# Output product of the attention in two halves, the first ahead of the transposes, in another accumulator bank

## The chip, the cores and the metric

The kernel runs on the 8 cores of one Trainium2 chip. The cores don't talk to each other: each has one of the 8 sequences of the batch and all weights, and all run the same program. The metric is the time in microseconds of the slowest core; the median of three runs is 837.57 us, from 836.94 to 838.21.

## What is computed

For every sequence (256 tokens of width 128) a stack of six layers, a memory scan over the 256 tokens, and the same stack again:

```python
x = x + 0.5 * ffn_ref(layernorm(x), ...)
x = x + attn_ref(layernorm(x), ...)          # the scan, 256 dependent steps
x = x + 0.5 * ffn_ref(layernorm(x), ...)

# ffn_ref, DEPTH = 6, HEADS = 16, DIM_HEAD = 64, WINDOW = 32
for i in range(DEPTH):
    x = attn_layer(shift_tokens(x), Wqkv[i], q_scale[i], k_scale[i], Wo[i]) + x
    x = ffn_layer(shift_tokens(x), ln_g[i], ...) + x

def attn_layer(x, Wqkv, qs, ksc, Wo):
    q, k, v = split(x @ Wqkv)                # each [tokens, 1024]
    q, k = rotary(l2norm(q) * qs), rotary(l2norm(k) * ksc)
    out = local_attention(q, k, v)           # softmax over 32 + 32 keys, 16 heads
    return out.reshape(b, n, 1024) @ Wo      # the product that the change moves
```

## The kernel before

Each layer's 256 tokens are cut into two halves of 128, so a stack is 12 streams, numbered s. The streams pass through three stations in turn: projection (p), attention (a) and feed-forward (f). The engines' programs are written out by hand, slot by slot. In slot n, stream n is at attention, n-1 at feed-forward and n+1 at projection, and each engine's instructions for the three are mixed in a fixed order. There are 11 slots in a stack in which both attention and projection run (22 in all); in one more slot per stack attention runs without a projection (`alone` is 1), and there TensorE is fed with dummy products from `keep_clock` (L318) where it would wait.

Every engine works its own list in order, and semaphores tie the lists together: `f_full`, `ot_done` and so on. A wait stands in front of the instruction behind it, and holds all that is queued after it on that engine. `count(per, s, k)` is the value that a semaphore has once stream s has made its k-th increment.

The 16 heads are 8 pairs, in two groups u = 0 and 1 of four pairs. The steps of TensorE that matter here, in their order in a slot:

- `attend(a, u)`, L1021, the values weighted by the probabilities, into `bank_o`.
- `out_T(a, 0)`, L1032: four transposes of group 0's result into `bank_t`; then `project(p, 5)`, L951, the last part of the projections, into a `bank_p`; then `out_T(a, 1)`, the same for group 1 into `bank_m`. `turn_bank` is `[bank_t, bank_m]`. ScalarE copies each of them into `oT` (`out_out`, L1206), which increments `ot_done`.
- `transpose_qk(p, n)`, L966, n from 0 to 3: four transposes each of the rotated queries and keys (`turned`), into a `bank_p`; ScalarE copies them out (`qk_out`, L1185). For n = 0 it waits until ScalarE has copied the last projection (`fill`, L1154, `v_rows`).
- `out_product(a)`, L1042: eight products of 128 x 128 x 128 that add up in the first 128 columns of `bank_m`. VectorE adds the residual to it (`residual`, L1375 and L1376, into `fs`).
- `means(a, 0)` and `means(a, 1)`, L1053: the layer norm's two products, each waiting for another engine. The reciprocal deviation comes from ScalarE (L1211, L1215, L1218); VectorE then makes `fn` (L1382, L1387), which `hidden`, L1062, needs in the next slot.

On GpSimd `turn` (L1488) adds up the rotated parts, and `norm_keys` (L1494) scales the keys; `transpose_qk(p, 3)` waits for the second `norm_keys`, which waits for ScalarE's `norms(p, 1)` (L1167, L1170). On ScalarE the order at this place is `out_out(a, 0)`, `norms(p, 0)`, `fill(p, 5)`, `out_out(a, 1)`, `qk_out(p, 0)`, `norms(p, 1)`, `qk_out(p, 1)`, `ffn_square(a)`.

Of the kernel before, what the change touches and what calls it, by code (L numbers as in the profile page):

```python
# [22 lines left out]
HALF = 128  # L23
# [3 lines left out]
PAIRS = HEADS // 2  # L27
GROUP_PAIRS = PAIRS // GROUPS
# [59 lines left out]
def wait(engine, sem, value):  # L88

    if value > 0:  # L90
        engine.wait_ge(sem, value)


def count(per, stream, k):

    return per * stream + k + 1
# [6 lines left out]
def build(nc, xT, w_qkv, w_o, w_1, w_2, smalls, scales, mem_w, consts, out, stacks=STACKS):  # L103
    ctx = ExitStack()
    with ctx:
        def sb(name, shape, dt=F32):
            return ctx.enter_context(nc.sbuf_tensor(name, shape, dt))

        def ps(name, cols):
            return ctx.enter_context(nc.psum_tensor(name, [128, cols], F32))  # L110

        def sem(name):
            return ctx.enter_context(nc.semaphore(name))
# [24 lines left out]
        wo = sb("wo", [128, 2, PAIRS, DIM])  # L138
# [7 lines left out]
        xs = sb("xs", [128, SEQ + 1])  # L146
        fs = sb("fs", [128, SEQ + 1])
# [7 lines left out]
        def act_sb(name, shape):  # L155
            return stack_memory.enter_context(nc.sbuf_tensor(name, shape, F32))
# [15 lines left out]
        oT = act_sb("oT", [128, 2, PAIRS, HALF])  # L172
# [29 lines left out]
        def mid_buffers():  # L202
# [41 lines left out]
        bank_t = ps("bank_t", 512)  # L244
        bank_m = ps("bank_m", 512)
# [10 lines left out]
        s_full, pt_full, o_full, ot_full, f_full = sem("s_full"), sem("pt_full"), sem("o_full"), sem("ot_full"), sem("f_full")  # L256
# [3 lines left out]
        prob_done, pt_done, ot_done = sem("prob_done"), sem("pt_done"), sem("ot_done")  # L260
# [5 lines left out]
        fs_done, fm_done, fn_done, hid_done = (  # L266
            sem("fs_done"), sem("fm_done"), sem("fn_done"), sem("hid_done"))
        x_ready, setup, mask_cast, skip_added = sem("x_ready"), sem("setup"), sem("mask_cast"), sem("skip_added")
# [49 lines left out]
        def keep_clock(pe, n, out):  # L318

            for _ in range(n):  # L320
                pe.matmul(out, identb[:, :], mask[:, 0, :], start=True, stop=True)

        SPARE_MID, SPARE_STACK = bank_o[0][:, 0:256], bank_p[0][:, 0:256]
# [470 lines left out]
        def mid_end_pe(pe):  # L794

            pe.matmul(bank_s[0][:, 0:SEQ], g.m[:, :], g.qT[:, :], start=True, stop=True).then_inc(fin_pe, 1)
            keep_clock(pe, 3, SPARE_MID)
            pe.wait_ge(fin_act, 1)
            pe.matmul(bank_s[1][:, 0:SEQ], wout_T, g.mem_T[:, :], start=True, stop=True).then_inc(fin_pe, 1)
# [14 lines left out]
        def stage_streams(stack, slot):  # L814

            first, end = stack * STREAMS, (stack + 1) * STREAMS
            inside = [n if first <= n < end else None for n in (slot, slot - 1, slot + 1)]
            return inside

        def slots(stack):  # L820
            return range(stack * STREAMS - 1, (stack + 1) * STREAMS + 1)

        def place(s):

            return s // HALVES, (s // HALVES) % 2, s % HALVES
# [86 lines left out]
        def _(pe):  # L912
            def layer_norm(stack):

                if stack == 0:
                    pe.wait_ge(x_in, 16)
                    pe.wait_ge(const_in, 16)
                else:
                    pe.wait_ge(fin_dve, 1)
                pe.matmul(bank_m[:, 0:SEQ], center_w, (skip if stack else x)[:, :], start=True, stop=True).then_inc(pro_pe, 1)  # L920
                if stack:
                    keep_clock(pe, 6, SPARE_MID)
                else:
                    pe.wait_ge(setup, 1)
                    warm_up(pe, 6)
                pe.wait_ge(pro_act, 3 * stack + 1)
                pe.matmul(bank_m[:, SEQ:2 * SEQ], mean_w, pro[:, 0, :], start=True, stop=True).then_inc(pro_pe, 1)
                if stack == 0:
                    warm_up(pe, 12)
# [67 lines left out]
            def probs_T(s, u):  # L997
                pe.wait_ge(prob_done, count(2, s, u))

                wait(pe, ot_done, count(2, s - 1, u))  # L1000
                if u:
                    wait(pe, x_ready, 2 * s)
                for c in range(GROUP_PAIRS):
                    last = pe.transpose(turn_bank[u][:, 128 * c:128 * c + 128], prob[:, u, 128 * c:128 * c + 128], ident)  # L1004
                last.then_inc(pt_full, 1)
# [26 lines left out]
                    last = pe.transpose(turn_bank[u][:, 128 * c:128 * c + 128], o[:, u, 128 * c:128 * c + 128], ident)  # L1032
                last.then_inc(ot_full, 1)

            def out_product(s):
                layer, p, j = place(s)
                if j == 0:
                    pe.wait_ge(wo_in[p], 16 * (layer // 2 + 1))
                pe.wait_ge(ot_done, count(2, s, 1))
                wait(pe, x_ready, 2 * s)  # L1040
                for c in range(PAIRS):
                    last = pe.matmul(bank_m[:, 0:HALF], wo[:, p, c, :], oT[:, s % 2, c, :], start=(c == 0), stop=(c == PAIRS - 1))  # L1042
                last.then_inc(f_full, 1)

            def means(s, step):
                _, _, j = place(s)
# [27 lines left out]
            for stack in range(stacks):  # L1074
                if stack:
                    mid_start_pe(pe)
                    scan_pe(pe)
                    mid_end_pe(pe)
                layer_norm(stack)
                if stack == 0:  # L1080
                    pe.wait_ge(setup, 6)
                if stack:
                    keep_clock(pe, 18, SPARE_MID)
                for slot in slots(stack):
                    a, f, p = stage_streams(stack, slot)
                    alone = 0 if p is not None else 1
                    if a is not None:
                        scores(a, 0)
                    if f is not None:
                        hidden(f)  # L1090
                    if a is not None:
                        scores(a, 1)
                    if f is not None:
                        keep_clock(pe, 6 * alone * (a is None), SPARE_STACK)
                        ffn_out(f)
                    if a is not None:
                        probs_T(a, 0)
                        keep_clock(pe, 10 * alone, SPARE_STACK)
                    if p is not None:
                        project(p, 0)  # L1100
                        project(p, 1)
                    if a is not None:
                        attend(a, 0)
                        keep_clock(pe, 6 * alone, SPARE_STACK)
                        probs_T(a, 1)
                    if p is not None:
                        project(p, 2)
                        project(p, 3)
                        project(p, 4)
                    if a is not None:  # L1110
                        attend(a, 1)
                        out_T(a, 0)
                    if p is not None:
                        project(p, 5)
                    if a is not None:
                        out_T(a, 1)
                        keep_clock(pe, 8 * alone, SPARE_STACK)
                    if p is not None:
                        transpose_qk(p, 0)
                    if a is not None:  # L1120
                        out_product(a)
                    if p is not None:
                        transpose_qk(p, 1)
                        transpose_qk(p, 2)
                    if a is not None:
                        keep_clock(pe, 7 * alone, SPARE_STACK)
                        means(a, 0)
                        keep_clock(pe, 5 * alone, SPARE_STACK)
                        means(a, 1)
                        keep_clock(pe, 12 * alone, SPARE_STACK)  # L1130
                    if p is not None:
                        transpose_qk(p, 3)
# [145 lines left out]
        def _(dve):  # L1278
# [91 lines left out]
            def residual(s):  # L1370

                _, _, j = place(s)
                t = HALF * j
                dve.wait_ge(f_full, count(4, s, 0))
                dve.tensor_tensor(fs[0:64, t:t + HALF], xs[0:64, t:t + HALF], bank_m[0:64, 0:HALF], ALU.add).then_inc(fs_done, 1)  # L1375
                dve.tensor_tensor(fs[64:128, t + 1:t + HALF + 1], xs[64:128, t + 1:t + HALF + 1], bank_m[64:128, 0:HALF], ALU.add)\  # L1376
                    .then_inc(fs_done, 1)

            def normalize(s):
# [31 lines left out]
            for stack in range(stacks):  # L1411
# [4 lines left out]
                for slot in slots(stack):  # L1416
                    a, f, p = stage_streams(stack, slot)
# [41 lines left out]
                    if a is not None:  # L1459
                        residual(a)  # L1460
# [100 lines left out]
```

## Time and profile before

| | us |
|---|---|
| median of three runs | 837.57 |
| the profiled execution, slowest core | 839.16 |
| its span from first to last instruction (core 4) | 837.3 |
| spans of the eight cores | 830.7 to 837.3 |
| the scan's products (L655), start of the first and the last | 288.8 and 566.2 |
| a slot with attention and projection | 19.7 |

The two stacks lie at both ends of the span, with the scan between them. An instruction's row gives its start, its duration, the engine, the source line and the tiles written and read; a bracket behind it is the time in which the engine sat idle just before, with what ended it. TensorE's products are pipelined: the row of a group of four reaches to the end of the last one, some tenths of a microsecond after the next group could begin. An fp32 product of 128 columns is two records. The DMA that a wait names need not be the one waited for, when a semaphore had long passed the value.

### The profile page before, as it was taken

What the parts mean: (1) busy time and instruction counts of PE and PEld (TensorE: products, weight loads), DVE (VectorE), ACT (ScalarE), POOL (GpSimd) and SP (SyncE); (2) the same over time, 40 slices, a digit from 0 to 9 for tenths busy, and PEclk for the clock granted to TensorE, in tenths of its full rate; (3) what the DMA queues carried; (4) which work ended last, traced back from release to release, by engine and by line L of the source; (5) the groups of instructions that cost most, each with busy time, mean ns of one, the idle gap of its engine ahead of it and who ended that gap; (6) DMA issues with size and microseconds to landing.
All of it is one profiled execution on the core that took longest, in us unless ns stands there. A gap on an engine that the chain in (4) does not pass through costs nothing.

```text
span 837.3 us, 24472 instructions; the slowest of 8 cores (830.7 to 837.3 us)
## 1 busy us (share of the span) xinstructions
PE 733.7 (88%) x9157; PEld 522.4 (62%) x9157; DVE 598.0 (71%) x2134; ACT 517.0 (62%) x1244; POOL 343.5 (41%) x615
## 2 busy tenths in 40 slices
PE   6899999899998788888888888889799999899997
PEld 3466666666666466666666666664466666666666
DVE  4576667777772688888888888883577767767773
ACT  3577777777773644444444444443477777777773
POOL 2454544445455732233233222221444545444440
PEclk9799999999999855555555555556899999999999
DMA  5735453535360000000000000000344453535220
GB/s 145 200 104 133 126 146 98 139 102 145 96 175 31 1 0 1 1 0 2 1 1 0 2 0 1 1 1 6 78 110 130 108 148 97 162 98 138 73 57 9
DMA packets 45599, 59.96 MB, mean 72 GB/s; under 512 B 9004, under 2 KB 27560, under 8 KB 45480
## 3 DMA queue, kind: packets, MB, share of 16 engines
q1 hardware_dynamic: 45480, 58.38, 26.0%
q8 instruction: 73, 1.20, 0.6%
q14 instruction: 46, 0.38, 0.2%
HBM read 34.26 MB, written 0.13 MB: 41 GB/s over the span
## 4 chain that ended last, share of the span: by engine, by line
PE 37%; DVE 22%; ACT 19%; issue 12%; SPq 5%; POOL 4%; DMA 2%; ACTq 0%; DVEq 0%; POOLq 0%
PE bank_p L951 6%; DVE poly L538 6%; PE bank_m L1042 5%; SPq L867 5%; PE bank_o L655 5%; PE bank_p L966 4%; DVE res L570 4%; DVE cap L597 3%; ACT L1273 3%; ACT res L678 3%; ACT v_rows L1154 3%; DVE bank_o L531 3%; PE bank_o L1021 2%; PE bank_m L1053 2%; PE bank_t L1004 2%
## 5 line engine op out<-in xcount | busy, mean ns | idle before, releaser
L655 PE MATMUL bank_o<-terms,ones 128*128 128x40 f32 x512 | 165.4, 424 | 35.2 <-POOL terms L773 25.4
L655 PEld LDWEIGHTS bank_o<-terms,ones 128*128 128x128 f32 x512 | 128.1, 311 | 86.7 <-POOL terms L773 61.6
L1488 POOL TENSOR_TENSOR turned<-prod 128x512 f32<-128x512 f32 x96 | 120.4, 1274 | 51.5 <-DVE prod L1324 51.5
L773 POOL TENSOR_TENSOR terms<-fac 128x20 f32<-128x20 f32 x254 | 56.9, 224 | 178.3 <-DVE fac L542 177.1
L951 PE MATMUL bank_p<-wqkv,xs 128*128 128x512 f32 x240 | 123.6, 629 | 5.4 <-DVE prod L1324 3.5
L685 ACT ACTIVATE w_rows<-cap,res 128x20 f32<-128x20 f32 x256 | 80.0, 312 | 71.4 <-DVE cap L597 70.1
L1482 POOL TENSOR_TENSOR diff<-diff,rnorm 128x512 f32<-128x512 f32 x48 | 50.1, 1044 | 135.5 <-DVE diff L1352 135.5
L678 ACT ACTIVATE res<-res 128x1 f32<-128x1 f32 x256 | 51.9, 203 | 78.4 <-DVE res L570 78.4
L1320 DVE TENSOR_TENSOR prod<-bank_p,rots 128x512 f32<-128x512 f32 x96 | 65.6, 683 | 33.0 <-ACT sq L1162 32.7
L1494 POOL TENSOR_TENSOR turned<-turned,rnorm 128x512 f32<-128x512 f32 x48 | 50.1, 1044 | 71.4 <-ACT rnorm L1170 67.7
L951 PEld LDWEIGHTS bank_p<-wqkv,xs 128*128 128x128 f32 x240 | 42.8, 195 | 51.0 <-issue 28.9
L1162 ACT ACTIVATE sq<-bank_p 128x512 f32<-128x512 f32 x96 | 56.8, 592 | 26.4 <-PE bank_p L951 23.8
L538 DVE TENSOR_TENSOR_SCAN poly<-w_rows,bank_o 128x40 f32<-128x40 f32 x256 | 60.4, 236 | 8.8
L966 PE MATMUL bank_p<-const,turned 128*128 128x128 f32 x384 | 56.5, 282 | 10.4 <-ACT v_rows L1154 7.1
L1324 DVE TENSOR_TENSOR prod<-bank_p,rots 128x512 f32<-128x512 f32 x96 | 65.2, 679 | 0.0
L597 DVE TENSOR_TENSOR_SCAN cap<-res 128x2 f32<-128x2 f32 x255 | 50.7, 199 | 19.0 <-ACT res L678 0.3
L1332 DVE TENSOR_REDUCE ssq<-sq 128x8 f32<-128x512 f32 x96 | 61.7, 665 | 0.0
L1021 PEld LDWEIGHTS bank_o<-v,probT 64*32 64x32 f32 x3072 | 33.8, 106 | 37.5 <-issue 35.7
L966 PEld LDWEIGHTS bank_p<-const,turned 128*128 128x128 f32 x384 | 43.9, 144 | 18.3 <-ACT v_rows L1154 13.9
L570 DVE TENSOR_TENSOR_SCAN res<-w_rows,poly 128x10 f32<-128x10 f32 x256 | 45.6, 178 | 8.9
L1042 PE MATMUL bank_m<-oT,wo 128*128 128x128 f32 x384 | 48.8, 280 | 0.0
L531 DVE TENSOR_TENSOR bank_o<-res,carry 128x4 f32<-128x4 f32 x256 | 41.9, 164 | 9.0 <-PE bank_o L655 8.3
(230 smaller groups left out, 1385.5 us busy)
## 6 DMA issues: line engine op xcount, KB each, us to landing
v<-v_rows SPq DMA_DIRECT2D x360, 65.0 KB
wqkv<-in_w_qkv SPq DMA_DIRECT2D x36, 512.0 KB, 4.7
wo<-in_w_o SPq DMA_DIRECT2D x12, 512.0 KB, 5.9
w<-in_w SPq DMA_DIRECT2D x12, 341.0 KB
scale_in<-in_scales SPq DMA_DIRECT2D x12, 128.0 KB, 3.5
w<-in_w SPq DMA_DIRECT2D x12, 128.0 KB
const<-in_consts SPq DMA_DIRECT2D x2, 256.0 KB, 8.2
w<-in_w SPq DMA_DIRECT2D x12, 42.5 KB
```

Of the source, the lines that this page charges most:

```text
L531: dve.tensor_tensor(bank_o[t % 2][:, BY_CARRY:BY_CARRY + 32].rearrange("p (a b) -> p a b", b=16)[:, :, 0:8:4], g.res[:, (t - 1) % 4, U_AT: ...
L538: dve.tensor_tensor_scan(g.poly[:, t % 2, :], w_row, bank_o[t % 2][:, 0:ROW], 0.0, ALU.mult, ALU.add).then_inc(scan_ready, 1)
L570: dve.tensor_tensor_scan(now[:, RESULT_AT:], w_row[:, 0:RESULTS], g.poly[:, t % 2, SLOTS - 1:ROW:SLOTS], 0.0, ALU.mult, ALU.add).then_inc( ...
L597: dve.tensor_tensor_scan(g.cap[:, :], now[:, ONE_AT:TWICE_P + 1:TWICE_P - ONE_AT], now[:, ROOT_AT:X_AT + 1:X_AT - ROOT_AT], HUGE, ALU.mult ...
L655: pe.matmul(bank_o[t % 2][:, 0:ROW], g.ones[:, :], g.terms[:, t, :], start=True, stop=True).then_inc(coef_full, 1)
L678: act.activation(now[:, ROOT_AT:ROOT_AT + 1], now[:, TAU_AT:TAU_AT + 1], ACT.Sqrt).then_inc(root_done, 1)
L685: act.activation(g.w_rows[:, t % (2 * STEPS), :].rearrange("p (a b) -> p a b", b=SLOTS)[:, :, 1:3], g.cap[:, 1:2].unsqueeze(2).to_broadcas ...
L951: pe.matmul(fill_bank[i][:, :], xs[:, HALF * j:HALF * j + HALF], wqkv[:, p, at:at + GROUP], start=True, stop=True).then_inc(proj_full, 1)
L966: last = pe.transpose(bank_p[n % 2][:, 128 * c:128 * c + 128], turned[:, n, 128 * c:128 * c + 128], ident)
L1042: last = pe.matmul(bank_m[:, 0:HALF], wo[:, p, c, :], oT[:, s % 2, c, :], start=(c == 0), stop=(c == PAIRS - 1))
L1320: dve.tensor_tensor(prod[:, n % 2, 0, :].rearrange("p (h d) -> p h d", d=HEAD_DIM), bank, c_table, ALU.mult).then_inc(prod_done, 1)
L1488: pool.tensor_tensor(turned[:, n, :], prod[:, n % 2, 0, :], prod[:, n % 2, 1, :], ALU.add).then_inc(turned_done, 1)
```

## The change

`out_product` gets an argument u and does four of the eight products. The first half waits only for group 0's `ot_done` and stands right behind `out_T(a, 1)`; the second half stands where the whole one stood. Both add up in `bank_t` instead of `bank_m`, and the wait for `x_ready` goes. `probs_T(s, 0)`, which writes `bank_t` next, waits in addition for `fs_done` of the stream before, the second residual addition. In the slots without a projection the eight dummy products behind `out_T(a, 1)` become four, behind the first half.

```diff
@@ probs_T
                 if u:
                     wait(pe, x_ready, 2 * s)
+                else:
+                    wait(pe, fs_done, count(2, s - 1, 1))
@@
-            def out_product(s):
+            def out_product(s, u):
                 layer, p, j = place(s)
-                if j == 0:
+                if j == 0 and u == 0:
                     pe.wait_ge(wo_in[p], 16 * (layer // 2 + 1))
-                pe.wait_ge(ot_done, count(2, s, 1))
-                wait(pe, x_ready, 2 * s)
-                for c in range(PAIRS):
-                    last = pe.matmul(bank_m[:, 0:HALF], wo[:, p, c, :], oT[:, s % 2, c, :], start=(c == 0), stop=(c == PAIRS - 1))
-                last.then_inc(f_full, 1)
+                pe.wait_ge(ot_done, count(2, s, u))
+                for c in range(GROUP_PAIRS * u, GROUP_PAIRS * (u + 1)):
+                    last = pe.matmul(bank_t[:, 0:HALF], wo[:, p, c, :], oT[:, s % 2, c, :], start=(c == 0), stop=(c == PAIRS - 1))
+                if u:
+                    last.then_inc(f_full, 1)
@@ the order of a slot
                         out_T(a, 1)
-                        keep_clock(pe, 8 * alone, SPARE_STACK)
+                        out_product(a, 0)
+                        keep_clock(pe, 4 * alone, SPARE_STACK)
                     if p is not None:
                         transpose_qk(p, 0)
                     if a is not None:
-                        out_product(a)
+                        out_product(a, 1)
@@ residual
-                dve.tensor_tensor(fs[0:64, t:t + HALF], xs[0:64, t:t + HALF], bank_m[0:64, 0:HALF], ALU.add).then_inc(fs_done, 1)
-                dve.tensor_tensor(fs[64:128, t + 1:t + HALF + 1], xs[64:128, t + 1:t + HALF + 1], bank_m[64:128, 0:HALF], ALU.add)\
+                dve.tensor_tensor(fs[0:64, t:t + HALF], xs[0:64, t:t + HALF], bank_t[0:64, 0:HALF], ALU.add).then_inc(fs_done, 1)
+                dve.tensor_tensor(fs[64:128, t + 1:t + HALF + 1], xs[64:128, t + 1:t + HALF + 1], bank_t[64:128, 0:HALF], ALU.add)\
```

TensorE's list in a slot with attention and projection, from the second group's turns to the layer norm, before (L1032 is `out_T`, L966 `transpose_qk`, L1042 the output product, L1053 the means):

```order
L1032 MATMUL bank_m<-const,o 128x128 [waits o_done]
L1032 MATMUL bank_m<-const,o 128x128 x3
L966 MATMUL bank_p<-const,turned 128x128 [waits turned_done,v_done]
L966 MATMUL bank_p<-const,turned 128x128 x3
L1042 MATMUL bank_m<-oT,wo 128x128 [waits x_ready,ot_done]
L1042 MATMUL bank_m<-oT,wo 128x128 x7
L966 MATMUL bank_p<-const,turned 128x128 [waits kn_done,prod_done]
L966 MATMUL bank_p<-const,turned 128x128 x3
L966 MATMUL bank_p<-const,turned 128x128 [waits turned_done,qk_done]
L966 MATMUL bank_p<-const,turned 128x128 x3
L1053 MATMUL bank_m<-fs,const 128x128 [waits fs_done]
```

The same place of the same engine after; the source lines behind the added wait are two higher, and the product is L1043:

```order
L1034 MATMUL bank_m<-const,o 128x128 [waits o_done]
L1034 MATMUL bank_m<-const,o 128x128 x3
L1043 MATMUL bank_t<-oT,wo 128x128 [waits ot_done]
L1043 MATMUL bank_t<-oT,wo 128x128 x3
L966 MATMUL bank_p<-const,turned 128x128 [waits turned_done,v_done]
L966 MATMUL bank_p<-const,turned 128x128 x3
L1043 MATMUL bank_t<-oT,wo 128x128 [waits ot_done]
L1043 MATMUL bank_t<-oT,wo 128x128 x3
L966 MATMUL bank_p<-const,turned 128x128 [waits kn_done,prod_done]
L966 MATMUL bank_p<-const,turned 128x128 x3
L966 MATMUL bank_p<-const,turned 128x128 [waits turned_done,qk_done]
L966 MATMUL bank_p<-const,turned 128x128 x3
```

Four of the eight products have moved ahead of the first group of `transpose_qk`; nothing else on TensorE has changed places, and the lists of the other engines keep their order.

In a slot without a projection TensorE's list, before (L321 are the dummy products):

```order
L1032 MATMUL bank_m<-const,o 128x128 [waits o_done]
L1032 MATMUL bank_m<-const,o 128x128 x3
L321 MATMUL bank_p<-mask,identb 128x256 x8
L1042 MATMUL bank_m<-oT,wo 128x128 [waits x_ready,ot_done]
L1042 MATMUL bank_m<-oT,wo 128x128 x7
L321 MATMUL bank_p<-mask,identb 128x256 x7
```

After:

```order
L1034 MATMUL bank_m<-const,o 128x128 [waits o_done]
L1034 MATMUL bank_m<-const,o 128x128 x3
L1043 MATMUL bank_t<-oT,wo 128x128 [waits ot_done]
L1043 MATMUL bank_t<-oT,wo 128x128 x3
L321 MATMUL bank_p<-mask,identb 128x256 x4
L1043 MATMUL bank_t<-oT,wo 128x128 [waits ot_done]
L1043 MATMUL bank_t<-oT,wo 128x128 x3
L321 MATMUL bank_p<-mask,identb 128x256 x7
```

The dummies between the turns and the second half of the product are four in place of eight, and the first half stands ahead of them.

## Rows read from the trace of the kernel before

**Rows 1.** The page: busy time and share by engine.

```profile
PE 733.7 (88%) x9157; PEld 522.4 (62%) x9157; DVE 598.0 (71%) x2134; ACT 517.0 (62%) x1244; POOL 343.5 (41%) x615
```

**Rows 2.** Busy time by stretch, with the granted TensorE clock (PEclk).

```profile
core 4: us, PE busy (x) PEld busy (x) DVE busy (x) ACT busy (x) POOL busy (x), PEclk, DMA share, GB/s
102.20:121.90 19.70, 18.11 (x340) 12.72 (x340) 14.38 (x32) 15.36 (x29) 9.15 (x10) 1.00 0.50 134
257.80:259.00 1.20, 1.20 (x6) 1.00 (x6) 0.04 (x1) 0.60 (x1) 1.20 (x4) 0.50 0.00 0
```

**Rows 3.** The chain that ended last, one slot of it: start, duration, what.

```profile
138.24 1.20 DMA v<-v_rows
139.44 0.60 ACT v_rows L1154
...
140.09 0.66 PE bank_p L966 x4
140.74 1.88 PE bank_m L1042 x16
142.63 0.87 PE bank_p L966 x8
```

**Rows 4.** Who waited for whom: in total, times, longest.

```profile
PE bank_p L966 <- ACT v_rows L1154: 7.1, 24, 0.7
```

**Rows 5.** Instructions in order of time, the same slot: start, duration, engine, line.

```profile
138.25 0.60 ACT L1206 ACTIVATE oT<-bank_t 128x512 f32<-128x512 f32 x1 [0.20 <-PE bank_t L1032]
138.27 1.13 PE L951 MATMUL bank_p<-wqkv,xs 128*128 128x512 f32 x2
...
139.24 0.60 PE L1032 MATMUL bank_m<-const,o 128*128 128x128 f32 x4
...
139.93 0.59 ACT L1206 ACTIVATE oT<-bank_m 128x512 f32<-128x512 f32 x1
140.09 0.66 PE L966 MATMUL bank_p<-const,turned 128*128 128x128 f32 x4 [0.25 <-ACT v_rows L1154]
...
140.57 1.86 PEld L1042 LDWEIGHTS bank_m<-oT,wo 128*128 128x128 f32 x16
140.58 2.05 PE L1042 MATMUL bank_m<-oT,wo 128*128 128x128 f32 x16
140.78 0.60 ACT L1185 ACTIVATE q<-bank_p 128x512 f32<-128x512 f32 x1 [0.26 <-PE bank_p L966]
...
141.95 0.31 ACT L1170 ACTIVATE rnorm<-nlog,const 128x16 f32<-128x16 f32 x1
...
142.66 0.28 DVE L1375 TENSOR_TENSOR fs<-xs,bank_m 64x128 f32<-64x128 f32 x1 [0.99 <-PE bank_m L1042]
...
143.01 1.04 POOL L1494 TENSOR_TENSOR turned<-turned,rnorm 128x512 f32<-128x512 f32 x1
...
143.10 0.60 ACT L1185 ACTIVATE k<-bank_p 128x512 f32<-128x512 f32 x1 [0.84 <-PE bank_p L966]
...
144.39 0.47 PEld L966 LDWEIGHTS bank_p<-const,turned 128*128 128x128 f32 x4
```

**Rows 6.** The same view: the start of its slot, and the slot after.

```profile
126.53 0.90 PE L1062 MATMUL bank_o<-fn,w 128*128 128x128 f32 x6 [0.37 <-DVE fn L1387]
...
159.53 0.60 PE L1032 MATMUL bank_m<-const,o 128*128 128x128 f32 x4
...
160.45 0.66 PE L966 MATMUL bank_p<-const,turned 128*128 128x128 f32 x4 [0.32 <-ACT v_rows L1154]
```

**Rows 7.** The slots without a projection, the same view: the second stack's.

```profile
823.92 1.04 PE L321 MATMUL bank_p<-mask,identb 128*128 128x256 bf16 x8
824.12 0.60 ACT L1206 ACTIVATE oT<-bank_m 128x512 f32<-128x512 f32 x1 [0.50 <-PE bank_m L1032]
824.79 2.03 PE L1042 MATMUL bank_m<-oT,wo 128*128 128x128 f32 x16
```

## The prediction, made before the changed kernel ran

> **What bounds the kernel now.** The page comes first: TensorE is busy for 88% of the span, VectorE for 71%, ScalarE for 62% [rows 1]. A share alone says little here, so next the busy times of one slot: of 19.7 us TensorE works 18.11, all of it at the full granted clock, 2.4 GHz [rows 2]. Then the chain of waits for one slot [rows 3]. The reader is to see that it runs through ScalarE's copy of the last projection (`v_rows`, L1154), the first four transposes of `transpose_qk`, the whole output product and the next eight transposes, one behind the other. The chain puts a DMA ahead of `v_rows`. I don't believe that link: the wait is for the copies of the stream before, which landed long ago, and the projection ends at 138.27 + 1.13 = 139.40 [rows 5], just before the copy starts at 139.44. So what is behind it is TensorE again.
>
> In the instructions in order of time, TensorE finishes the second group's turns, then waits for `v_rows` and only then transposes [rows 5]. That wait comes 24 times, 7.1 us in all [rows 4]; 22 of them are slots with attention and projection. The four products that need only group 0's turned result could run in it: that result was copied out by 138.25 + 0.60 = 138.85 [rows 5].
>
> **How large the hole is.** A row's duration holds the pipeline's tail, so I go from start to start. Eight transposes take 0.87 in the chain [rows 3], 0.109 each; four take 0.44. The turns start at 139.24, so TensorE could take the next group at 139.68, and takes it at 140.09: 0.41 us. In the slot after it is 160.45 - 159.53 - 0.44 = 0.48 [rows 6]. The mean idle time in the group of waits, 7.1/24 = 0.30, plus the hidden tail, 0.41 - 0.25 = 0.16, gives 0.46, but two of the 24 waits stand in slots without attention, and the longest is 0.7. I take 0.42.
>
> **The change, part by part.**
>
> The products themselves: eight before and eight after, 16 records in 1.88 us [rows 3], 0.118 each; half of them is 0.94. The first half now starts at about 139.68 and ends at 140.62. `v_rows` is done by 139.44 + 0.60 = 140.04, so `transpose_qk(p, 0)` follows without a wait until 141.06, and the second half until 142.00. It needs `ot_done` of group 1, at 139.93 + 0.59 = 140.52: also no wait. Before, what follows the product could start at 140.58 + 1.88 = 142.46.
>
> The seams: before, TensorE went from transposes to products once, now twice, and back to transposes once more as well. Into the product the row shows 0.05: four transposes ahead of it take 140.58 - 140.09 = 0.49 instead of 0.44 [rows 5]. Out of it I see none, since the product's 1.88 is just 16 products. So the slot gains the hole less one seam, 0.42 - 0.05 = 0.37: **22 x 0.37 = 8.1 us.** Bounds for one slot: 0.20, if the two new seams cost 0.11 each, twice what is seen, and 0.48, the hole of [rows 6] with free seams.
>
> The Trainium skill bears on the seams, in "TensorE: Matmul & The Clock Gate", section "Part 3: Packing small matmuls": a weight load overlaps running matmuls only when it goes to other rows of the array. Here every load fills all of them. By that rule a seam would show a load by itself.
>
> The row speaks otherwise: the product's weights begin to load at 140.57, while the transposes' row lasts until 140.75, and 16 loads of 1.86 us go along with 16 products in 1.88 [rows 5, 3]. So the forecast stays with the row, and exposed loads become a rival.
>
> What is behind the product. `residual` on VectorE has been idle for 0.99 when it starts [rows 5], so it moves up with the product. Then the means, ScalarE's square, logarithm and exponential, `fn`, and in the next slot `hidden`, which TensorE waits 0.37 for [rows 6]: all are in series, so the whole 0.37 gets through to where the next slot begins. The layer-norm chain passes it on to the projections of that slot, and these to its attention.
>
> What gets later. The first turned queries leave TensorE 0.94 later relative to the turns, 0.53 to 0.6 later on the clock of this slot, since the hole was there: ScalarE starts `qk_out(p, 0)` at about 141.36 instead of 140.78. Behind it in ScalarE's queue stand `norms(p, 1)`, `qk_out(p, 1)` and `ffn_square`. ScalarE idled from 141.38 to 141.70 ahead of the norms, so they slip by 0.28: `rnorm` ends at 142.54 instead of 142.26 [rows 5]. GpSimd doesn't take it up before 143.01, so that is free. `qk_out(p, 1)` should start at 143.10 - 0.37 = 142.73; ScalarE is free at 142.54. Free too, with 0.2 to spare.
>
> GpSimd's key scaling ends at 143.01 + 1.04 = 144.05, and does not move within the slot. `transpose_qk(p, 3)` loads its weights at 144.39 [rows 5]. It can gain 0.30 at most; the missing 0.07 is covered by TensorE's 0.37 of idle time ahead of `hidden` [rows 6]. Without that cover the slot gains 0.30.
>
> The wait on `fs_done` in `probs_T(s, 0)`: behind it are the probabilities' transposes and the projections. TensorE has waited for that same value at `means(s - 1, 0)`, so it costs nothing. The removed wait on `x_ready` had long been met. Other bank, same readers: VectorE reads the sum in `bank_t` while TensorE writes a `bank_p`, as before. No DMA moves.
>
> The two slots without a projection: before, eight dummies lie between turns and product, from 823.92 to 824.79, 0.109 each [rows 7]. Four fewer ahead of the product's end save 4 x 0.109 = 0.43. The second half can't start before `ot_done` at 824.12 + 0.60 = 824.72; it would start at about 825.3, so it doesn't wait. In the first stack's such slot the clock is at half, 1.2 GHz, for a stretch at this place [rows 2], where four dummies are worth up to 0.85, but the products slow down as well. I take 0.43 for each: **0.9 us**, bounds 0.4 and 1.7.
>
> **Sum.** 8.1 + 0.9 = 9.0 us. The profiled execution took 839.16 us (span 837.3), which becomes 830.2. The median of the runs before is 837.57, 1.6 below that execution; against it the forecast is **828.6 us**. With the bounds, 22 x 0.20 + 0.4 = 4.8 and 22 x 0.48 + 1.7 = 12.3, the forecast's own extremes are 832.8 and 825.3.
>
> **The rivals.**
>
> *GpSimd or ScalarE holds part of it.* If the time ahead of `hidden` doesn't cover `transpose_qk(p, 3)`, scores and what VectorE makes of them start 0.07 late in each slot: 22 x 0.30 + 0.9 = 7.5, 830.1. If in addition the late queries push `qk_out(p, 1)` by 0.1, 22 x 0.20 + 0.9 = 5.3, 832.3. For it: margins of 0.07 and 0.2 are thin. Against it: both come out positive. Chance 0.16.
>
> *Exposed weight loads at the seams.* A product's load is 1.86/16 = 0.116 in a stream, a transpose's 0.47/4 = 0.117 [rows 5]. If both come bare, the slot gains 0.42 - 0.23 = 0.19, 22 x 0.19 + 0.9 = 5.1: 832.5. For it: nothing in the rows; against it: the load that starts under the transposes. Chance 0.10.
>
> That is the rival which the Trainium skill's rule on overlapping weight loads, in "TensorE: Matmul & The Clock Gate", Part 3, would make of this place.
>
> *The hole comes back.* The wait for `v_rows` goes, but another that was hidden under it takes its place: `means(p)` waiting for VectorE, or `transpose_qk(p, 1)` for ScalarE. Only the slots without a projection gain: 836.7. Against it: VectorE and ScalarE idle 0.99 and 0.84 at this place [rows 5]. Chance 0.05. That the two halves don't overlap the wait at all (the first half too late, because `out_out(a, 0)` is) would give the same; the result is there 0.8 us early, so this is within that 0.05.
>
> *Slower: the split product drains TensorE at each seam.* Where groups of another kind meet, TensorE may run empty before it goes on; in this trace a group that starts on an empty engine shows 0.25 idle and 0.16 of tail [rows 5], 0.41. Two seams of that size are 0.82 - 0.42 = 0.40 lost per slot, 22 x 0.40 - 0.9 = 7.9: 845.5. It decides from 0.23 per seam on. The one seam of this kind that is there costs 0.05, so the chance is 0.06.
>
> **How the numbers follow.** Forecast 0.63, ScalarE or GpSimd 0.16, loads 0.10, hole comes back 0.05, slower 0.06. The measurement of this kernel tells about 0.2%, 1.7 us, from no change. Faster by more: 0.63 + 0.16 + 0.10 = 0.89, less 0.02 for larger misses of the same kinds, 0.87; within: 0.05 + 0.02 = 0.07; slower 0.06. The range: the forecast reaches down to 825.3, though the mean hole of 0.48 isn't likely in every slot (0.42 + 1.7 gives 826.6); upwards 832.5 takes in two rivals, and 1 us is added for their own spread. 826.3 to 833.5 leaves out the last two cases and the extremes.
>
> **What would show it.** In the profile after: four products (8 records) between the turns and the first group of `transpose_qk`, start to start 0.94; the wait of L966 for L1154 gone, except in the two slots without attention; from the turns' start to the second half's end about 2.8 us instead of 3.2; slots of 19.3 us instead of 19.7; GpSimd as the releaser of `transpose_qk(p, 3)`, with waits below 0.1. The prediction is wrong if the seams show gaps over 0.1, if ScalarE's square starts late behind `qk_out(p, 1)`, or if slots get shorter by less than 0.3 with the wait gone.

## The result, and the profile after

| | median, us | ratio to before (95%) |
|---|---|---|
| before | 837.89 | |
| changed kernel | 829.20 | 0.9891 (0.9865 to 0.9917) |
| the same kernel in a later comparison | 828.62, beside 839.69 | 0.9864 (0.9844 to 0.9885) |

The forecast was 828.6 us, in a range of 826.3 to 833.5. The time came out as forecast, but not for all of the stated reasons: the change is worth more in a slot than was worked out, and two things take part of it away again. The ratios leave out executions in which one half of the chip ran disturbed; so a ratio and a quotient of two medians differ a little.

The profiled execution took 830.39 us. The page, busy time by engine:

```profile
span 828.6 us, 24444 instructions; the slowest of 8 cores (818.0 to 828.6 us)
PE 728.2 (88%) x9149; PEld 520.3 (63%) x9149; DVE 604.8 (73%) x2134; ACT 515.4 (62%) x1244; POOL 343.0 (41%) x615
```

TensorE has the same share as in [rows 1], so the share tells nothing here. Only the waits and the order of time show what happened. The changed kernel's instructions in order of time, in the slot that [rows 5] show of before (start, duration, engine, line; in brackets the idle time ahead and what ended it):

```profile
136.37 0.48 PEld L1034 LDWEIGHTS bank_m<-const,o 128*128 128x128 f32 x4 [0.54 <-DVE o L1369]
136.49 0.60 PE L1034 MATMUL bank_m<-const,o 128*128 128x128 f32 x4
...
136.82 0.97 PEld L1043 LDWEIGHTS bank_t<-oT,wo 128*128 128x128 f32 x8
...
136.93 1.06 PE L1043 MATMUL bank_t<-oT,wo 128*128 128x128 f32 x8
137.19 0.59 ACT L1209 ACTIVATE oT<-bank_m 128x512 f32<-128x512 f32 x1
...
137.71 0.47 PEld L966 LDWEIGHTS bank_p<-const,turned 128*128 128x128 f32 x4
137.82 0.60 PE L966 MATMUL bank_p<-const,turned 128*128 128x128 f32 x4
138.15 0.97 PEld L1043 LDWEIGHTS bank_t<-oT,wo 128*128 128x128 f32 x8
138.26 1.06 PE L1043 MATMUL bank_t<-oT,wo 128*128 128x128 f32 x8
...
139.04 0.91 PEld L966 LDWEIGHTS bank_p<-const,turned 128*128 128x128 f32 x8
...
139.79 0.60 ACT L1188 ACTIVATE k<-bank_p 128x512 f32<-128x512 f32 x1 [0.26 <-PE bank_p L966]
...
140.27 1.04 POOL L1497 TENSOR_TENSOR turned<-turned,rnorm 128x512 f32<-128x512 f32 x1
...
141.43 0.42 PEld L966 LDWEIGHTS bank_p<-const,turned 128*128 128x128 f32 x4 [0.27 <-ACT q L1188]
...
142.86 0.93 PE L1064 MATMUL bank_o<-fn,w 128*128 128x128 f32 x6
```

Read TensorE's weight loads (PEld, the row that loads the fixed operand of the matmuls), since these wait first. They follow one another at 136.37, 136.82, 137.71, 138.15 and 139.04: turns, first half, transposes, second half, next transposes, with no hole and no seam. From the turns' loads to those behind the product it is 139.04 - 136.37 = 2.67 us. In the kernel before it was 142.35 - 139.11 = 3.24, by these two rows of its slot, which [rows 5] leave out:

```profile
139.11 0.49 PEld L1032 LDWEIGHTS bank_m<-const,o 128*128 128x128 f32 x4 [0.54 <-DVE o L1366]
...
142.35 0.91 PEld L966 LDWEIGHTS bank_p<-const,turned 128*128 128x128 f32 x8
```

**So the slot gained 0.57 us there, not 0.37.** Slots without a stall or a late engine take 19.11 to 19.17 us from turns to turns, against 19.67 to 19.76. The 0.57 also reaches the next slot: `hidden` (L1064 here) starts 142.86 - 136.37 = 6.49 us after the turns' loads, and in the kernel before 146.17 - 139.11 = 7.06:

```profile
146.17 0.93 PE L1062 MATMUL bank_o<-fn,w 128*128 128x128 f32 x6 [0.19 <-DVE fn L1387]
```

The waits, in total, times, longest:

```profile
PE bank_p L966 <- POOL turned L1497: 7.3, 11, 2.0
PE bank_s L991 <- DVE diff L1355: 5.9, 15, 1.7
PE bank_o L1023 <- issue: 3.6, 4, 1.5
PE bank_s L991 <- issue: 3.0, 5, 1.3
PE bank_p L966 <- ACT v_rows L1157: 1.4, 2, 0.7
```

The wait of [rows 4] is left only in the two slots without attention. Others have grown. One is TensorE's for GpSimd: 7.3 us on this core, of which 3.1 stood in the kernel before (two waits). It stands ahead of `transpose_qk(p, 3)`, here in a slot of the second stack:

```profile
601.74 0.48 PEld L1034 LDWEIGHTS bank_m<-const,o 128*128 128x128 f32 x4 [0.54 <-DVE o L1369]
...
605.93 1.04 POOL L1497 TENSOR_TENSOR turned<-turned,rnorm 128x512 f32<-128x512 f32 x1
...
606.24 0.49 PE L1055 MATMUL bank_m<-fq,const 128*128 128x128 f32 x2 [0.37 <-ACT fq L1214]
...
607.12 0.63 PE L966 MATMUL bank_p<-const,turned 128*128 128x128 f32 x4 [0.39 <-POOL turned L1497]
...
608.46 0.93 PE L1064 MATMUL bank_o<-fn,w 128*128 128x128 f32 x6
```

The keys are scaled at 605.93 + 1.04 = 606.97, and TensorE, which could have gone on at about 606.5, shows 0.39 of idle time. The slot shown first depends on GpSimd too: its scaling ends at 140.27 + 1.04 = 141.31, and the last transposes load at 141.43. But there it ends 4.94 us after the turns' loads, as in the kernel before (144.05 - 139.11), and the idle time ahead of `hidden` covers that. In this slot it ends 606.97 - 601.74 = 5.23 after them, and `hidden` starts at 6.72 instead of 6.49. Such slots, if nothing else holds them, take about 19.35. TensorE's wait for VectorE's `diff` (5.9 us, 3.3 in the kernel before) grows along with this one: it falls back to 3.3 when GpSimd is out of the way, as shown further down.

Another has no releaser ("issue") and stands mostly inside the groups of small products. One of the longer ones:

```profile
629.35 0.79 PE L991 MATMUL bank_s<-k,q 64*32 64x32 f32 x58 [0.18 <-DVE diff L1355]
...
631.42 0.31 PE L991 MATMUL bank_s<-k,q 64*32 64x64 f32 x6 [1.28 <-issue]
```

58 of the 64 products run, and the last six come 1.28 us later though no semaphore lies between them. Averaged over the cores and without the scan, all idle times of TensorE without a releaser come to 2.6 us per core in the kernel before and 5.1 in this one. Those inside the small products alone (L991 and L1023) rise from 0.8 to 3.5.

In the slot without a projection, here the second stack's, the dummies between the halves are four, and the stretch from the turns to what follows the product is 817.98 - 815.26 = 2.72 us; before it was 826.66 - 823.43 = 3.23:

```profile
815.26 0.66 PE L1034 MATMUL bank_m<-const,o 128*128 128x128 f32 x4 [0.44 <-DVE o L1369]
815.76 1.06 PE L1043 MATMUL bank_t<-oT,wo 128*128 128x128 f32 x8
816.65 0.60 PE L321 MATMUL bank_p<-mask,identb 128*128 128x256 bf16 x4
817.09 1.06 PE L1043 MATMUL bank_t<-oT,wo 128*128 128x128 f32 x8
817.98 0.93 PE L321 MATMUL bank_p<-mask,identb 128*128 128x256 bf16 x7
```

22 slots of 0.57 and two of 0.51 are 13.6 us. Measured are 9 to 11 (9.1 and 11.4 by the two ratios). So some 2 to 4.5 us are given back, and the experiments had two questions: what makes 0.57 out of 0.37, and where the rest goes.

### The profile page after: what moved, and what is told of

It is laid out like the page before. It is cut to its first block, busy times and chain, and to the rows that moved or that the text cites. A ratio compares the mean times of both kernels' runs of the same rounds, so it can differ in the third digit from the quotient of the medians.

```text
span 828.6 us, 24444 instructions; the slowest of 8 cores (818.0 to 828.6 us)
## 1 busy us (share of the span) xinstructions
PE 728.2 (88%) x9149; PEld 520.3 (63%) x9149; DVE 604.8 (73%) x2134; ACT 515.4 (62%) x1244; POOL 343.0 (41%) x615
## 4 chain that ended last, share of the span: by engine, by line
issue 31%; DVE 22%; POOL 22%; PE 17%; ACT 7%; DMA 1%; POOLq 0%; SPq 0%; DVEq 0%; ACTq 0%
POOL turned L1491 12%; DVE poly L538 6%; PE bank_o L655 5%; POOL diff L1485 4%; DVE res L570 4%; DVE cap L597 4%; ACT res L678 3%; DVE bank_o L531 3%; PE bank_p L951 2%; POOL turned L1497 2%; DVE fac L542 2%; PE bank_s L621 2%; PE bank_p L621 2%; POOL rots L1477 1%; PE bank_t L1043 1%
## 5 line engine op out<-in xcount | busy, mean ns | idle before, releaser
L966 PE MATMUL bank_p<-const,turned 128*128 128x128 f32 x384 | 54.9, 276 | 10.5 <-POOL turned L1497 7.3
L1023 PEld LDWEIGHTS bank_o<-v,probT 64*32 64x32 f32 x3072 | 34.2, 107 | 42.2 <-issue 40.4
L966 PEld LDWEIGHTS bank_p<-const,turned 128*128 128x128 f32 x384 | 43.1, 141 | 16.6 <-ACT q L1188 11.4
L991 PE MATMUL bank_s<-k,q 64*32 64x64 f32 (+1 forms) x3072 | 42.7, 224 | 10.0 <-DVE diff L1355 5.9
L1043 PE MATMUL bank_t<-oT,wo 128*128 128x128 f32 x384 | 50.8, 275 | 0.0
```

What stands on the lines that cost most here:

```text
L966: last = pe.transpose(bank_p[n % 2][:, 128 * c:128 * c + 128], turned[:, n, 128 * c:128 * c + 128], ident)
```

## The experiments

Each kernel ran in five rounds beside the kernel before. Gains in us below are the ratio's, at a time before of 839.

**The order undone.**

```diff
                         out_T(a, 1)
-                        out_product(a, 0)
-                        keep_clock(pe, 4 * alone, SPARE_STACK)
+                        keep_clock(pe, 8 * alone, SPARE_STACK)
                     if p is not None:
                         transpose_qk(p, 0)
                     if a is not None:
+                        out_product(a, 0)
                         out_product(a, 1)
```

> The changed kernel with its order undone: both halves of the product stand behind the first transposes again, with eight dummy products in the slots without a projection; the other bank (bank_t), the wait on fs_done and the dropped wait on x_ready stay. Theory (the gain is the hole ahead of the first transposes, filled with four products): 837.9 us within 1, slots of 19.7 us, TensorE waits for v_rows 24 times, 7 us in all. Rival (the bank or the changed waits bring it): 829 to 832 us with the hole still there.

Measured: 836.63 us, ratio 0.9976 (0.9962 to 0.9991). The hole is back, 7.1 us in 24 waits. But the kernel is 2 us faster than before, and its slots take 19.57 to 19.65. The expectation missed those 2 us, 0.1 per slot. TensorE's weight loads in one slot:

```profile
137.95 0.49 PEld L1034 LDWEIGHTS bank_m<-const,o 128*128 128x128 f32 x4 [0.54 <-DVE o L1369]
...
138.93 0.42 PEld L966 LDWEIGHTS bank_p<-const,turned 128*128 128x128 f32 x4 [0.49 <-ACT v_rows L1157]
...
139.31 1.87 PEld L1043 LDWEIGHTS bank_t<-oT,wo 128*128 128x128 f32 x16
...
141.10 0.91 PEld L966 LDWEIGHTS bank_p<-const,turned 128*128 128x128 f32 x8
```

From the transposes' loads to the product's it is 0.38, against 140.57 - 140.09 = 0.48 in [rows 5]. What still differs from the kernel before is the bank with its guards (the wait on `fs_done` added, that on `x_ready` dropped), and that the product's first half no longer waits for group 1's turned result.

**The same with the full wait put back.**

```diff
             def out_product(s, u):
-                pe.wait_ge(ot_done, count(2, s, u))
+                pe.wait_ge(ot_done, count(2, s, 1))
```

> The order-undone kernel (both halves behind the first transposes, in bank_t), and the first half waits for group 1's turned result too, as the whole product did. It tells what made that kernel 2 us faster than the kernel before. Theory (there the product waited 0.1 us for group 1's copy behind the transposes, hidden in what I took for a seam, and the split wait ends that): back to 838.5 us within 1, slots of 19.67 to 19.75, 0.48 us between the weight loads of L966 and of the product. Rival (the bank brings it): 836.6 within 1, slots of 19.6.

Measured: 839.25 us, ratio 1.0004 (0.9993 to 1.0016). The 0.48 is back:

```profile
140.20 0.48 PEld L1034 LDWEIGHTS bank_m<-const,o 128*128 128x128 f32 x4 [0.54 <-DVE o L1369]
141.18 0.42 PEld L966 LDWEIGHTS bank_p<-const,turned 128*128 128x128 f32 x4 [0.49 <-ACT v_rows L1157]
141.66 1.86 PEld L1043 LDWEIGHTS bank_t<-oT,wo 128*128 128x128 f32 x16
143.44 0.91 PEld L966 LDWEIGHTS bank_p<-const,turned 128*128 128x128 f32 x8
```

So the bank and its guards by themselves bring nothing. In the kernel before the product waited for group 1's copy, 140.52 in [rows 5], its loads starting at 140.57. A wait of 0.1 us that ends while the transposes still stream leaves no idle time in a TensorE row.

**Only the slots without a projection.**

```diff
+                        if alone:
-                        out_product(a, 0)
+                            out_product(a, 0)
                         keep_clock(pe, 4 * alone, SPARE_STACK)
                     if p is not None:
                         transpose_qk(p, 0)
                     if a is not None:
+                        if not alone:
+                            out_product(a, 0)
                         out_product(a, 1)
```

> The first half goes ahead only in the two slots without a projection, with four dummies; in the 22 others both halves stand behind the first transposes. Theory: 837.9 less the 0.9 us charged to these two slots, 837.0 within 1. Rival (much of the gain lies at the end of each stack, since in core 4's trace the stretch from the last turns of the first stack to the first ones of the second shrank from 350.5 to 348.3 us): 835 us or less.

Measured: 834.83 us, ratio 0.9960 (0.9945 to 0.9975). That is 3.4 us below the kernel before, and would look like the rival's. But 2.0 of it belong to the split wait, which this kernel has as well. The two slots bring what is left, 1.3 us by the two ratios, whose intervals overlap, and about 2 x 0.51 in the trace. The theory's number missed for that reason; its charge for the two slots was 0.9.

**More seams.**

```diff
-                        transpose_qk(p, 0)
+                        out_product(a, 0, (0, 1))
+                        transpose_qk(p, 0, (0, 1))
+                        out_product(a, 0, (2, 3))
+                        transpose_qk(p, 0, (2, 3))
```

> The changed kernel with two more seams in each of the 22 slots: two products, two transposes, two products, two transposes in place of four and four; the same work. Theory (a seam between products and transposes costs nothing, as weights load under the matmuls ahead): 829.2 us within 1. Rival (each seam shows a weight load, 0.12 us): 829.2 + 22 x 0.23 = 834.3. Rival (TensorE runs empty, 0.41 each): 847.

Measured: 829.19 us, ratio 0.9893 (0.9869 to 0.9917), the changed kernel's. Both rivals fall. The weight loads (L1049 is the product, L970 the transposes, L1039 the turns):

```profile
137.59 0.49 PEld L1039 LDWEIGHTS bank_m<-const,o 128*128 128x128 f32 x4 [0.54 <-DVE o L1381]
...
138.04 0.53 PEld L1049 LDWEIGHTS bank_t<-oT,wo 128*128 128x128 f32 x4
...
138.56 0.20 PEld L970 LDWEIGHTS bank_p<-const,turned 128*128 128x128 f32 x2
...
138.73 0.53 PEld L1049 LDWEIGHTS bank_t<-oT,wo 128*128 128x128 f32 x4
...
140.29 0.80 PEld L970 LDWEIGHTS bank_p<-const,turned 128*128 128x128 f32 x7
```

140.29 - 137.59 = 2.70 for the stretch that takes 2.67 with two seams fewer.

**One place further ahead.**

```diff
-                        out_T(a, 1)
                         out_product(a, 0)
+                        out_T(a, 1)
```

> The changed kernel with the first half one place further ahead, before group 1's turns instead of behind them. It fills no hole there, since TensorE goes from the last projection to these turns without one (136.48 to 136.49 in the changed kernel's trace), and pushes the turns and ScalarE's copy of them back by 0.9 us. Theory (what counts is the hole, not how early the product begins): the second half waits for group 1's copy, some 0.4 us in each of the 22 slots, so back to 836 us, from 834 to 839. Rival (the earlier the first half, the better): 829 us or less.

Measured: 840.54 us, ratio 0.9998 (0.9982 to 1.0014): nothing is left of the gain, more than was expected against it. Group 1's turns and ScalarE's copy of them come 0.9 later, so the product's second half, behind the transposes, now waits for that copy. In sum that wait is about as large as the one removed:

```profile
PE bank_t L1043 <- ACT oT L1209: 7.4, 26, 0.7
```

One of them in order of time; the four transposes ahead would let the product start after 0.44, and it starts 0.85 after them:

```profile
145.24 0.60 PE L966 MATMUL bank_p<-const,turned 128*128 128x128 f32 x4
146.09 1.16 PE L1043 MATMUL bank_t<-oT,wo 128*128 128x128 f32 x8 [0.25 <-ACT oT L1209]
```

**GpSimd out of the way**, in the changed kernel and in the one before. The third addition of turned parts moves ahead of the first key scaling, so the second scaling ends earlier. The edit is the same in both:

```diff
                         turn(p, 1)
+                        turn(p, 2)
                         norm_keys(p, 0)
-                        turn(p, 2)
                         turn(p, 3)
```

> The changed kernel, and on GpSimd turn(p, 2) changes places with norm_keys(p, 0), into time in which GpSimd is idle; the second norm_keys then ends some 0.7 us earlier. Theory (the changed kernel's TensorE now waits for GpSimd ahead of transpose_qk(p, 3), 7.3 us in 11 waits on core 4): these waits fall below 2 us, and the time to 826.5 us, from 825 to 828.5. Rival (this wait only takes the place of a later one, for VectorE's fn and the scores' maxima): waits gone, time 829 within 1.

> The kernel before with the same exchange on GpSimd. Theory: there transpose_qk(p, 3) had 0.3 us to spare behind GpSimd, so nothing: 837.9 within 1. Rival (GpSimd was a limit in the kernel before as well): 835.5 or less.

Measured: 825.63 us, ratio 0.9846 (0.9827 to 0.9866), in the changed kernel; 837.76, ratio 0.9991 (0.9978 to 1.0005), in the kernel before. The same edit brings nothing there, and here makes the fastest kernel of this study that works with all its weights. The waits of that core in the changed kernel with the exchange:

```profile
PE bank_p L966 <- POOL turned L1497: 1.6, 1, 1.6
PE bank_s L991 <- DVE diff L1355: 3.3, 2, 1.7
```

What is left of these two is at the stacks' starts. On this core the slots now take 19.10 to 19.22 us, but for two with a stall in them.

The changed kernel and this one once more, beside each other on one chip:

> The changed kernel once more, on the same chip as its neighbour with the exchange on GpSimd, so that both are compared beside each other: 829 us within 1.5, TensorE's stalls without releaser 5 us per core on the mean, its waits for GpSimd ahead of the last transposes 5 us.

> The changed kernel with the exchange on GpSimd, once more. Theory (taking GpSimd out of TensorE's way is worth 3 us): 825.6 us within 1, 3 us below its neighbour. Rival (the first comparison was a matter of the runs): within 1 us of it. Stalls: if they fall with the exchange, as in the first run (3.3 us per core against 5.1), they depend on where TensorE waits; if they are 5 again, that was chance.

Measured: 828.62 us, ratio 0.9864 (0.9844 to 0.9885), and 826.28, ratio 0.9846 (0.9824 to 0.9867). TensorE's waits for GpSimd are 5.6 us per core in the first. The exchange was worth 3.8 us by the first pair of ratios and 1.5 by the second, whose intervals overlap. That it removes the wait is shown, and that there is some gain is likely; its size isn't settled between these. The stalls are 4.6 us per core and 2.9, as the first time (5.1 and 3.3).

**The stalls: less traffic.** In the changed kernel and in the one before, the DMA transfers of the projection and output weights (`wqkv` and `wo`) of the layers from the third on are cut to slivers. So those layers work with old weights; the instructions and waits stay.

```diff
-                cols = slice(INNER * "qkv".index(kind), INNER * "qkv".index(kind) + INNER)
+                cols = slice(INNER * "qkv".index(kind), INNER * "qkv".index(kind) + (INNER if layer < 2 else 64))
@@ load_wo
+                n = PAIRS if layer < 2 else 1
-                sp.dma_start(wo[:, layer % 2, :, :], w_o[layer % LAYERS].rearrange("(c p) n -> p c n", p=128)).then_inc(wo_in[layer % 2], 16)
+                sp.dma_start(wo[:, layer % 2, 0:n, :], w_o[layer % LAYERS].rearrange("(c p) n -> p c n", p=128)[:, 0:n, :]).then_inc(wo_in[layer % 2], 16)
```

> The changed kernel with the weight loads of layers 2 and up cut to a sliver (64 of 1024 columns of each part of wqkv, one of eight pairs of wo), so those layers work with old weights; same instructions, same waits. Question: TensorE's stalls without a releaser in the groups of small products (mean over the cores 5.1 us, against 2.6 in the kernel before). Theory (they come with the DMA traffic of the weights, from which TensorE's own instructions have to be fetched beside): stalls below 1.5 us per core, time 826 us or less. Rival (they belong to TensorE's queue, not to traffic): stalls as before, time 829 within 1.

> The kernel before with the same slivers in place of the weights of layers 2 and up. Theory: stalls from 2.6 us per core to below 1.5, time 836.5 us within 1; so the change is worth more without traffic than with it, 10 us or more between this run and the one with the changed order. Rival: stalls and time as in the kernel before, 837.9 within 1, and the difference stays 8.7.

Measured: 823.44 us, ratio 0.9812 (0.9798 to 0.9825), and 837.09, ratio 0.9971 (0.9960 to 0.9982). The stalls fall to 1.5 and 1.1 us per core. Those inside the small products are 0.9 and 0.5, against 3.5 and 0.8 with all the traffic.

Without the traffic the changed order is worth 0.9971 - 0.9812 = 0.0159, 13.3 us, give or take 1.5, which is near what the slots add up to, 13.6. With it, it is 9.1 and 11.4, give or take 2. So the weights' traffic costs the changed kernel 4.4 to 6.6 us and the kernel before 2.4. That it costs the changed one more is clear by the first measurement and likely by the second, and the stalls in the traces say the same. What TensorE lacks while it stalls isn't in the records. The page lists a DMA queue of the kind "instruction" (q8, 1.20 MB). That TensorE's own instructions come late beside the weights would fit both runs, but it isn't shown: no run separates it from another effect of that traffic.

**The two losses hang together.** The prices above, 1.5 to 3.8 us for GpSimd and 2 to 4 more for the traffic, add up to 3.5 to 8 us, and only 2 to 4.5 are missing, so they overlap. The traces of all cores show where. Leave out the first slot of each stack, and call GpSimd late where its second scaling ends more than 5.15 us after the turns' loads. In the changed kernel it is late in 20 of the 39 slots that follow a slot with stalls of over 0.2 us, and in 12 of the 121 others. With the traffic cut it is late in 10 of 160 instead of 32. So about two thirds of the late scalings go with the stalls, by one profiled execution of each kernel. How a stall makes GpSimd late in the next slot was not traced.

## Why the prediction was right, and where it wasn't

*What bounds the kernel, and the hole*: right. TensorE runs through the slot without pause except for such waits; the hole was real, the four products filled it, and everything behind the product moved up. With the order undone the hole and all but 2 us of the time come back.

*The size, 0.37 per slot*: too small, and this is the term that failed. It measured 0.57, in the sum 12.5 us instead of 8.1. Two readings were off. The hole was taken from TensorE's starts, 0.41; by the weight loads it is 140.09 - 139.11 less the 0.45 that four of them take (136.82 - 136.37), 0.53. With a load still to do at the end of the wait, the matmul's row opens with it, and 0.12 of the hole lies inside that row. And the 0.05 that I called a seam and even charged a second time was the rest of a 0.1 us wait for group 1's copy. Its rows were there: the copy ends at 140.52, and the loads start at 140.57 [rows 5]. The two don't simply add up, since four loads that follow a wait take 0.38 and in a stream 0.44. The kernel with the order undone separates them: 141.10 - 137.95 = 3.15 for the stretch, so 0.09 of the 0.57 are the split wait and 0.48 the order.

*The seams*: they are free (two more of them cost 0.03 us together), so the forecast's charge was wrong and its choice against the rivals right. Both rivals, exposed loads and an emptied TensorE, fall with the run that adds seams.

The Trainium skill's rule in "TensorE: Matmul & The Clock Gate", Part 3, that weights load under running matmuls only for other rows of the array, doesn't hold for these rows: loads of full 128 x 128 weights keep pace with the matmuls, 0.11 to 0.12 us apart, throughout. The Trainium skill, in the same Part, also lets a load run ahead when it goes to a background weight buffer. These rows would fit that case, but they don't show which buffer a load goes to.

*GpSimd and ScalarE*: the text had the cap for `transpose_qk(p, 3)`, as 0.30; it is 0.22, since these loads start 0.12 after the scaling and not at once (5.28 after the turns' loads before, 141.43 - 136.37 = 5.06 now). The cover ahead of `hidden` did better than was said: it took in all of the missing 0.35, as long as the scaling ended at 4.94. The step that failed is that the scaling "does not move within the slot". In nine slots of core 4 it ends 0.27 to 0.47 later than 4.94, and TensorE is idle for 0.37 to 0.44 in each, where waits below 0.1 had been forecast. In the kernel before it was as late in four slots already. So the rival that had 0.16 is true in part, though not by the margin that it named. ScalarE's margin of 0.2 behind the late queries held: ScalarE is idle for 0.26 when `qk_out(p, 1)` starts in the slot shown.

*The slots without a projection*: 0.43 each was said, 0.51 came, the split wait again in it.

*Not foreseen*: TensorE's stalls inside the small products. They were there in the kernel before, 0.8 us in the small products, and the text said nothing of them; now they are 3.5.

*The slower rival*: nothing of it shows; the seams it priced at 0.41 each are free.

So 828.6 against 829.2 is an undersized gain and two losses left out, which nearly cancel. The nearness of the two numbers says nothing for the working.

## What to carry to other kernels

Measure a hole ahead of a group of matmuls from weight load to weight load, and look for the semaphore that ends just before a group begins even where no idle time is shown: splitting a step lets its first part drop the wait of the second. Put the work into the hole itself and not ahead of a step that another engine waits for: the same four products one place earlier pushed back group 1's turns, and that gave back everything. When one engine gets faster, ask which engine had only some tenths of a microsecond to spare behind it, and look at every slot for that and not at one, since its margin changes from slot to slot. Then move that engine's step into its idle time in the same edit.

## What the runs showed of the hardware

- Going between groups of fp32 products and of transposes of full width costs TensorE nothing measurable: 0.03 us for two more switches, 2.70 against 2.67.
- Full 128 x 128 fp32 weights load while the matmuls ahead still run: 16 loads in 1.86 us beside 16 matmuls in 1.88.
- In streams of small products TensorE stalls for up to 1.8 us at a time with nothing to wait for that the profile shows, 0.8 us per core here before and 3.5 after. These stalls fall to 0.5 and 0.9 when the DMA transfers of weights, 512 KB each, shrink to slivers. Their cause isn't shown.
- A wait that ends while the group ahead still runs leaves no idle time in the matmul row: 0.1 us per slot here, 2 us in all.
